# Moving one load to the end of SyncE's order in a two-layer convolution kernel

## The edit

In `fin` of SyncE, the loop over the quarters has the rows' load at m == 1, between the input load of quarter 0 and the store of quarter 2. Where a batch c is in its last layer (steps 2 to 7), the load now stands at m == 4 (KT), behind the store of quarter 3 and the input load of quarter 3. In steps 0 and 1 it stays at m == 1.

```diff
                     if c is not None and m < (EARLY if last_batch(b) else KT):
                         store_result(c, m)
                     if b is not None and m >= 1 and not alone(b) and not second_last(b):
                         load_x1(b, m - 1)
-                    if a is not None and m == 1:
+                    if a is not None and m == (KT if c is not None else 1):
                         load_rows(a)
```

## The program it belongs to

```python
x = x + L0(group_norm(x)) ; x = x + L1(group_norm(x))

# L0
xz = silu(einsum('oc,bchw->bohw', in_proj_w, x) + b)
x_ssm, res, gate = split(xz, 3)
xf = silu(depthwise_conv1d(x_ssm.reshape(B, d_inner, N)) + dw_b)
x_h = gather(xf, perm)                       # per head, sorted order of the tokens
dt, B_t, C_t = gather(dbc_w @ xf + dbc_b, perm)   # dt through softplus
y = selective_scan(x_h, dt, A, B_t, C_t, D)
y = gather(y, argsort(perm)) * silu(gate) + res
return silu(out_proj_w @ y + out_proj_b)

# L1
return weight @ x + bias
```

## Baseline

| what | value |
|---|---|
| time, median of 3 (lowest to highest) | 1422.36 us (1421.32 to 1423.3) |
| profiled execution: its own time, span | 1422.41 us, 1420.6 us |
| busy: PE, DVE, ACT, POOL | 87%, 57%, 50%, 30% of the span |
| queue q1 (all of SyncE's transfers): bytes, share of 16 engines | 109.46 MB, 24.3% |
| chain that ended last: PE, issue, POOL, DVE, ACT, DMA | 42%, 17%, 12%, 11%, 10%, 7% |

### One profiled run, no edit

The page is one execution under the profiler, slowest core; times in us unless marked ns, Lnnn a source line. Parts: engine busy times, 40 slices in busy tenths (PEclk is TensorE's granted clock), DMA queues, the critical chain, the costliest instruction groups (busy, mean ns, idle before and its releaser), DMA issues.

```text
span 1420.6 us, 16076 instructions
## 1 busy us (share of the span) xinstructions
PE 1235.8 (87%) x5453; PEld 631.9 (44%) x5453; DVE 810.5 (57%) x1193; ACT 715.3 (50%) x977; POOL 427.6 (30%) x451
## 2 busy tenths in 40 slices
PE   2785657999999998999899999999999988987997
PEld 0342423445345454545345454545445534553442
DVE  6855765555564756656564756665564543564333
ACT  4253445455664376535564386536654455425334
POOL 0062713304602082204702083205511262105200
PEclk9876768999999999999999999999999998997998
DMA  7116342201832057201831056302831072201102
GB/s 266 55 53 224 119 158 60 60 30 42 283 90 71 1 168 226 59 30 61 278 84 59 0 191 203 88 1 92 273 75 45 14 261 77 75 30 60 30 1 88
DMA packets 83168, 144.81 MB, mean 102 GB/s; under 512 B 25504, under 2 KB 58288, under 8 KB 80944
## 3 DMA queue, kind: packets, MB, share of 16 engines
q1 hardware_dynamic: 69392, 109.46, 24.3%
q0 software_dynamic: 12288, 34.68, 7.5%
q10 hardware_dynamic: 1440, 0.05, 0.1%
HBM read 92.19 MB, written 51.98 MB: 101 GB/s over the span
## 4 chain that ended last, share of the span: by engine, by line
PE 42%; issue 17%; POOL 12%; DVE 11%; ACT 10%; DMA 7%; SPq 1%; ACTq 0%; DVEq 0%; POOLq 0%
PE c_ps L812 12%; POOL rows L1695 7%; PE c_ps L636 6%; PE c_ps L637 6%; PE c_ps L638 6%; DMA x<-in_x 4%; POOL yg L1636 2%; POOL gate_p L1693 2%; PE b_ps L783 2%; PE b_ps L784 2%; ACT decay L1004 1%; DMA rows<-rows_sb,idx_a 1%; DVE decay L1431 1%; DVE d_rhs L1470 1%; PE c_ps L801 1%
## 5 line engine op out<-in xcount | busy, mean ns | idle before, releaser
L812 PE MATMUL c_ps<-u_xs,out_w 128*128 128x512 f32 x512 | 229.6, 601 | 4.2 <-ACT gr L1044 3.7
L636 PE MATMUL c_ps<-xn,in_w 128*128 128x512 f16 x448 | 171.5, 383 | 12.7 <-ACT gr L1044 11.4
L637 PE MATMUL c_ps<-xn,in_w 128*128 128x512 f16 x448 | 171.1, 382 | 0.0
L638 PE MATMUL c_ps<-xn,in_w 128*128 128x512 f16 x448 | 170.8, 381 | 0.0
L1695 POOL DMA_INDIRECT rows<-rows_sb,idx_a x128 | 150.8, 1178 | 33.5 <-issue 28.8
L1636 POOL DMA_INDIRECT yg<-y_rows,idx_c x128 | 147.7, 1154 | 37.8 <-issue 36.9
L812 PEld LDWEIGHTS c_ps<-u_xs,out_w 128*128 128x128 f32 x512 | 97.2, 192 | 120.4 <-issue 105.4
L1063 ACT ACTIVATE gr<-c_ps,out_b 128x512 f32<-128x512 f32 x64 | 44.0, 687 | 202.1 <-PE c_ps L812 202.1
L636 PE MATMUL a_ps<-decay,in_w 128*128 128x512 f16 x256 | 105.0, 410 | 32.9 <-ACT u_xs L982 17.6
L1615 POOL TENSOR_TENSOR rs<-gv,cst 128x4 f32<-128x4 f32 (+1 forms) x11 | 15.0, 1363 | 371.4 <-DVE gv L1297 371.4
L1666 POOL TENSOR_TENSOR w_own<-w_end,cst 128x256 f32<-128x256 f32 x16 | 10.0, 622 | 349.5 <-DVE w_end L1444 349.5
(11 more groups left out here) (215 smaller groups left out, 2370.6 us busy)
## 6 DMA issues: line engine op xcount, KB each, us to landing
xp<-rows SPq DMA_DIRECT2D x16, 1092.0 KB, 7.4
xa<-in_x SPq DMA_DIRECT2D x8, 2048.0 KB, 9.7
y_rows<-xp SPq DMA_DIRECT2D x16, 1024.0 KB, 4.6
x<-in_x SPq DMA_DIRECT2D x28, 512.0 KB, 5.2
rows_sb<-c_rows SPq DMA_DIRECT2D x56, 256.0 KB, 4.6
out<-x SPq DMA_DIRECT2D x28, 512.0 KB, 3.0
xn<-in_in_w SPq DMA_DIRECT2D x1, 2048.0 KB, 7.8
rows<-rows_sb,idx_a POOLq DMA_INDIRECT x128
```

The lines of the kernel that those rows point to most:

```text
L636: nc.tensor.matmul(out, w[:, 0, kt, cols], hi[kt], start=kt == 0, stop=False)
L637: nc.tensor.matmul(out, w[:, 0, kt, cols], lo[kt], start=False, stop=False)
L638: mm = nc.tensor.matmul(out, w[:, 1, kt, cols], hi[kt], start=False, stop=kt == KT - 1)
L812: mm = nc.tensor.matmul(c_ps[c_bank(c, use)][:, :], out_w[:, kt, m * P:(m + 1) * P], u[:, kt, :], start=kt == 0, stop=kt == KT - 1)
```

## Forecast, written ahead of the run

The boundary was taken to end when nabs lets VectorE go on, with nabs waiting for the rows instead of the input: 5 x 0.8 less about 1.5, some +2 us, giving 1424 us, range 1414 to 1434.

## On the chip

The edit cost 0.85% of the run time.

The changed kernel takes 1435.42 us (median of 5, 1431.04 to 1436.69), against 1422.36 us before: a ratio of 1.0085, interval 1.0065 to 1.0106, so slower by some 12 to 13 us.

A forecast was written before the change was run, and what follows sets the result against it.

The forecast's parts named there:

- the rows' load held up the input loads: SyncE's in-order queue at the handover: quarter 1's input load lands at about 859.4 behind the rows; moved, near 851.
- VectorE's idle time ahead of its second difference: VectorE at the boundary: idle 1.09 us until it subtracts at 862.04, waiting for quarter 1; this goes.
- this wait would be replaced by one for the rows: VectorE at nabs: xp is there at about 864, where nabs now runs at 863.18; 0.8 us later, in five steps.
- the rows would be issued behind the last store and the last input load: SyncE's queue: store at 850.33 takes some 3.0 us, then the last input load and rows at about 854.0 and 854.6.
- 8 us later: SyncE's issue of the rows: at about 854.6 after the change, against 845.85 before.
- the next term, the rows' landing: Rows transfers: median 7.4 us, the second of a pair behind a 512 KB load estimated at 9.5; xp there at about 864.
- one of the five boundaries, which ran later than the others, would gain: One of the five steps, now later than the others, gains; the sum of 5 x 0.8 is taken less about 1.5.
- a slower case: DMA rings: rows share with the input load ahead and next xa behind, take 12 us; nabs 3 us later five times, 1436 us.
- TensorE meets the softplus later anyway: TensorE at the boundary: its wait behind ScalarE's wait for the input goes too, but it meets the softplus later anyway.
- the last batch's load has slack: The sixth rows load, the last batch's: has slack, so the 0.8 us delay is counted in five steps only.

## Afterwards

### Why the prediction was wrong

The forecast was no change (1424 us, 1414 to 1434); 1435.42 us was measured, 0.85% slower than before. The main cause is that the sorted rows land too late: VectorE's first read of them, nabs, which starts the softplus, has to wait for the second of the two rows transfers and runs 13.5 us later over five batch boundaries. With the rows' load one place later instead of three, behind one early input load, nabs is 6.3 us earlier than before and the kernel takes 1413.46 us (ratio 0.9936). Ahead of the last input load, nabs is 6.1 us late and the ratio 1.0046.

- That the rows' load held up the input loads, and that VectorE's idle time ahead of its second difference (1.1 to 2.6 us a boundary) would go: right. It went, and in the kernel with the rows one place later it went without a new wait.
- That this wait would be replaced by one for the rows: right in kind. That the rows would be issued behind the last store and the last input load, 19.8 us behind the boundary's first store: right, 19.8 us on the mean (the "8 us later" in the prediction is 8.75 by its own figures).
- The step that failed is the size of the next term, the rows' landing. The prediction gave the second rows transfer 9.5 us, counted from the issue of the first, had the rows there at about 864 us, 0.8 us behind where nabs ran, and so came to some +2 us in all. Measured, the second transfer took 10.3 to 11.5 us, mean 10.9, and from its own issue, which is 0.4 to 0.6 us behind the first. So of the 1.9 us a boundary that were missed, 1.4 are the longer transfer and some 0.6 its later issue. Nabs came 2.7 us later on the mean of the five boundaries (31.4 us behind the boundary's first store instead of 28.7). The base was low: the 7.4 us that the estimate started from is the median of both transfers of every pair of the run. Nabs needs the second one, and that took 9.4 to 11.0 us, mean 10.3, already before the change, with no input load right ahead of it; nothing waited for it there, since nabs ran 5.5 us or more behind its landing.
- That one of the five boundaries, which ran later than the others, would gain, some 1.5 us: wrong. Nabs ran 1.3 us later there too (31.10 us behind the first store instead of 29.82).
- That in a slower case the 2 MB load of xa behind the rows would share the rings with them: wrong. With that load moved behind the rows' landing the changed kernel still took 1434.81 us, and the second rows transfer still 10.8 us on the mean. The case's time (1436 us by nabs 3 us later five times) was nearly what happened, but not by its cause.
- That TensorE meets the softplus later anyway, so that its wait doesn't count: this left out what stands behind the wait. Where TensorE had waited 2.37 us ahead of quarter 2 of the projection, it now waited 5.66 us ahead of quarter 3, and the 12 matmuls behind ran at half clock, 2.6 us on the path at that boundary. With the wait filled by 24 matmuls whose result isn't used, the changed kernel took 1424.6 us. But half clock cost time before the change too: with 10 such matmuls in its own wait, one quarter earlier, the kernel before took 1417.16 us instead of 1421.87. By that difference about 4 of the 12 us are the clock's and about 8 us the rows' alone, loosely bounded; by the traces the stretch behind nabs is only 1.0 us longer than before over the five boundaries. The clock's exact part stays open.
- That the last batch's load has slack: right. Moved alone it gave 1422.91 us, ratio 1.0007. Even so that step is 2.2 us longer in the changed kernel, which the prediction didn't have, and why stays open.

### What to carry to other kernels

When a large transfer holds up small ones in a queue that issues in order, move it behind the one that is waited for, not behind all of them: here one place was worth 9 us, three places cost 13. Reckon the landing of the transfer that the reader needs last, from its own issue, by what just that transfer takes in the trace at this place and not by the median of all of its line; compare it with the time at which the reader is ready once its other wait is gone. A transfer with several us of slack shows nowhere among the waits, and its price matters as soon as the slack is used. Where a change leaves TensorE with a longer wait, look at the spacing of the matmuls behind it, and also at the spacing behind the old one, as only the difference is new.

### What the runs showed of the hardware

Not every pause of TensorE was followed by half clock. In the kernel before, 2.37 us of waiting were followed by half clock, but only after some six matmuls at full clock; in the kernel with the rows one place later a wait of 2.78 us, one quarter of the projection further on, was followed by full clock (0.22 us from one matmul to the next, granted clock 1.00 in the stretch):

```profile
862.65 0.39 PE L636 MATMUL a_ps<-decay,in_w 128*128 128x512 f16 x1 [2.78 <-ACT u_xs L982]
862.87 0.38 PE L637 MATMUL a_ps<-wide,in_w 128*128 128x512 f16 x1
```

VectorE's first difference of the boundary (L1370) took 2.22 us instead of 1.22 in the changed kernel, where GpSimd's pass of the next quarter ran beside it from 858.94 us; before, the two didn't overlap there. GpSimd's timeline after:

```profile
858.94 1.19 POOL L1652 TENSOR_SCALAR gr<-x,cur 128x1024 f32<-128x1024 f32 x1
```

The Trainium skill, "SBUF — State Buffer", section "SBUF: two separate sides", says that the port pair that VectorE and GpSimd share is an exclusive lock, also for an instruction of VectorE with two inputs in SBUF beside one of GpSimd that reads SBUF, as these two do; the 1.0 us agrees. In the kernel with the rows one place later the first L1370 took 2.22 us too, and that kernel was faster all the same.
